# Attention with mixed heads and a routed feed-forward: value rows spread by transfers, one fused norm, softmax scaling two units behind

## The chip, the cores and the metric

One core of a Trainium2 chip runs the whole kernel. The metric is the device time of one execution in microseconds (us). Engines are named as in the profile: PE and PEld (TensorE and its weight loads), DVE (VectorE), ACT (ScalarE), POOL (GpSimd), SP (SyncE, which here only issues transfers).

## What is computed

For 32 images: 196 patches become tokens, 77 text tokens follow, so N = 273 tokens of 128 features. Then one attention block with 8 heads whose logits and whose probabilities are mixed over the heads, and one feed-forward block in which each token goes to 2 of 8 experts.

```python
h = concatenate([patches(x) @ w_tok.T + b_tok, txt], axis=1)        # 32 x 273 x 128
q, k, v = heads(layernorm(h) @ w_qkv.T + b_qkv)
q, k = rope2d(q), rope2d(k)
logits = einsum('bhij,gh->bgij', q @ k.T * 16 ** -0.5, w_pre)
attn = einsum('bhij,gh->bgij', softmax(logits), w_post)
h = h + merge(attn @ v) @ w_out.T + b_out
xn = layernorm(layernorm(h)) * ln_g + ln_b
conf, top_i = top_2(softmax(xn @ Wg))
o = gelu(xn @ W1[e] + b1[e]) @ W2[e] + b2[e]                         # the two chosen e
h = h + layernorm(layernorm(h + sum(conf * o))) * out_g + out_b
```

Everything is float32.

## The kernel before, in words

Five engine programs are written out by hand and meet at semaphores. The first stage is attention with the choice of experts. Each program runs `step(i, par)` for image i, and a step has nine slots u = 0 to 8, one for each unit. A unit is two blocks of 128 score rows: 4 heads by 32 tokens make a block, 2 head groups by 9 token blocks make 18 blocks. `par` is i mod 2.

For unit u: PE computes the scores into one of two pairs of PSUM banks (`scores`, L1133, which waits until the exponentials of unit u - 2 have left that pair). DVE takes the negated row maxima (`row_max`, L832). ACT computes the exponentials and their sums (`exps`, L635). DVE inverts the sums (`row_sums`, L827), ACT multiplies the rows by them (`scaled`, L644), DVE transposes them in 32 by 32 blocks (`turn`, L844), and PE multiplies them by the values (`weighted`, L1150), two of 18 blocks in a slot. `done_before(i, u, lag)` names the unit that lies `lag` slots back: `scaled` runs one slot after its `exps`, `turn` two slots after.

Between these, each slot carries work of other images, set by `if u == ...` lines in the four `step` functions: tokens of image i + 2 (`tok`, `token_stats`, `norm1`, `normed`), queries, keys and values of image i + 1 (`xn_T`, `normedT`, `queries`, `keys`, `rope_mul`, `swap`, `rope_add_q`, `q_scale`, `vproj`, `values`), the output projection and second norm of image i - 2 (`proj`, `residual`, `norm2`, `normed2`, `kept2`, `xhat`, `x2T_`, `gate`), and the choice of experts and the scatter of rows of image i - 3 (`top`, `experts`, `shares`, `rank`, `place`, `scatter`).

The value rows are needed on 128 partitions, as 4 copies (one for a head) of 32 tokens. Before, ACT writes the transposed normed tokens four times (`normedT`, L659, 1152 columns), and `vproj` multiplies them in 9 matmuls of 128 rows, three groups of three in slots 6, 8 and 1. After each group DVE multiplies the PSUM result by `w_post` for both head groups (`values`, L820). The second norm is a norm of a norm: POOL computes the first factor (`norm2`), ACT applies it (`normed2`, L675), POOL computes the second (`kept2`), ACT applies that (`xhat`, L685).

SP's queue in a step: the store of `H1`, two transfers that swap halves for the queries, the text rows, two for the keys, the next image's pixels. On every engine a waiting instruction holds what stands behind it.

After attention come a table of tiles, 76 expert tiles, and the sums of the two experts with the last norm (`slots`). The change doesn't touch these but for where `b2` is loaded.

## Time and profile before

| what | value |
|---|---|
| three runs, median (lowest to highest) | 1351.06 us (1350.53 to 1357.54) |
| the profiled execution | 1348.94 us |
| its span in the profile | 1347.0 us |
| PE, PEld busy | 1165.0, 984.4 us |
| DVE, ACT, POOL busy | 985.2, 999.3, 782.7 us |
| chain that ended last | PE 49%, DVE 24%, issue 11%, ACT 8%, POOL 6% of the span |

The span runs from the first to the last instruction that the profiler saw; the execution's own time is 1.9 us longer. Busy shares are means over stages with different limits, so the attention stage has to be read by itself. A line such as `L644 ACT` is line 644 of the kernel on ScalarE; a wait names the instruction that waited and the one that released it.

### The profile page before, as it was taken

What the parts mean: (1) busy time and instruction counts of PE and PEld (TensorE: products, weight loads), DVE (VectorE), ACT (ScalarE), POOL (GpSimd) and SP (SyncE); (2) the same over time, 40 slices, a digit from 0 to 9 for tenths busy, and PEclk for the clock granted to TensorE, in tenths of its full rate; (3) what the DMA queues carried; (4) which work ended last, traced back from release to release, by engine and by line L of the source; (5) the groups of instructions that cost most, each with busy time, mean ns of one, the idle gap of its engine ahead of it and who ended that gap; (6) DMA issues with size and microseconds to landing.
All of it is one profiled execution on the core that took longest, in us unless ns stands there. A gap on an engine that the chain in (4) does not pass through costs nothing.

```text
span 1347.0 us, 29403 instructions
## 1 busy us (share of the span) xinstructions
PE 1165.0 (86%) x7082; PEld 984.4 (73%) x7083; DVE 985.2 (73%) x3131; ACT 999.3 (74%) x2880; POOL 782.7 (58%) x1585
## 2 busy tenths in 40 slices
PE   5888999899989999899989999984499999997774
PEld 4777777777777777777777777763499999995321
DVE  3778788888888888878888888863466666664665
ACT  1588888888888888888888888883255555553776
POOL 2113655665566665665566565667466666665766
PEclk8899999999999999999999999987699999998998
DMA  7111211112111211112111211100322222222663
GB/s 274 29 35 40 60 52 50 47 49 63 46 51 47 64 45 47 47 48 62 46 51 47 64 47 32 30 22 28 87 82 76 81 77 80 81 82 78 185 183 108
DMA packets 79436, 91.72 MB, mean 68 GB/s; under 512 B 13252, under 2 KB 69695, under 8 KB 78994
## 3 DMA queue, kind: packets, MB, share of 16 engines
q1 hardware_dynamic: 67504, 66.48, 17.4%
q0 software_dynamic: 11008, 19.06, 4.6%
q10 hardware_dynamic: 866, 5.55, 1.1%
q8 instruction: 20, 0.33, 0.1%
q14 instruction: 38, 0.31, 0.1%
HBM read 51.94 MB, written 30.64 MB: 61 GB/s over the span
## 4 chain that ended last, share of the span: by engine, by line
PE 49%; DVE 24%; issue 11%; ACT 8%; POOL 6%; DMA 2%; DVEq 1%; SPq 0%; ACTq 0%; POOLq 0%
PE PS L1133 10%; PE PS L1281 10%; PE PS L1150 7%; DVE turned L844 6%; PE PS L1082 6%; DVE bst L774 3%; PE PS L1268 3%; PE PS L1269 3%; PE PS L1270 3%; DVE nmax L832 2%; DVE VP L820 2%; ACT E L635 2%; PE PS L1115 2%; ACT qs L625 2%; PE PS L1256 1%
## 5 line engine op out<-in xcount | busy, mean ns | idle before, releaser
L1133 PE MATMUL PS<-kT,qs 128*128 128x273 f32 x1152 | 324.0, 404 | 58.7 <-ACT qs L625 54.2
L644 ACT ACTIVATE E<-E,rsum 128x273 f32<-128x273 f32 x576 | 269.0, 515 | 106.8 <-DVE rsum L827 106.6
L1150 PE MATMUL PS<-turned,VP 128*128 128x273 f32 x1152 | 315.8, 397 | 8.4 <-ACT oT L653 3.0
L1133 PEld LDWEIGHTS PS<-kT,qs 128*128 128x128 f32 x1152 | 206.5, 192 | 98.1 <-issue 49.3
L635 ACT ACTIVATE E<-PS,nmax 128x273 f32<-128x273 f32 x576 | 270.0, 473 | 5.0 <-DVE nmax L832 4.6
L1150 PEld LDWEIGHTS PS<-turned,VP 128*128 128x128 f32 x1152 | 217.1, 191 | 65.3 <-DVE VP L820 11.2
L832 DVE TENSOR_REDUCE nmax<-PS 128x2 f32<-128x546 f32 x288 | 206.2, 716 | 25.7 <-PE PS L1133 23.4
L544 POOL DMA_INDIRECT dram_routed<-xr,slu x192 | 190.8, 994 | 55.4 <-issue 55.4
L844 DVE STREAM_TRANSPOSE turned<-E 128x576 f32<-128x576 f32 x288 | 221.4, 769 | 0.0
L585 POOL DMA_INDIRECT dram_results<-arena,du x152 | 156.7, 1031 | 63.3 <-issue 62.3
L1281 PE MATMUL PS<-w2s,VP 128*128 x1216 | 147.7, 275 | 0.0
L734 ACT ACTIVATE VP<-PS,b1f 128x256 f32<-128x256 f32 x304 | 119.2, 474 | 33.8 <-PE PS L1270 33.8
L1281 PEld LDWEIGHTS PS<-w2s,VP 128*128 128x128 f32 x1216 | 142.2, 192 | 0.0
L625 ACT ACTIVATE qs<-qT,small 128x288 f32<-128x288 f32 x256 | 132.9, 521 | 8.7 <-POOL qT L454 8.7
L820 DVE TENSOR_TENSOR VP<-PS,small 128x768 f32<-128x768 f32 x96 | 91.3, 951 | 28.9 <-PE PS L1115 28.9
L635 ACT ACTIVATION_READ_ACCUMULATOR E<-PS,nmax 128x1 f32 x576 | 111.1, 193 | 0.0
L827 DVE RECIPROCAL rsum<-esum 128x2 f32<-128x2 f32 x288 | 44.5, 155 | 89.9 <-ACT E L635 89.7
L1082 PEld LDWEIGHTS PS<-wtok,arena 128*98 128x98 f32 x768 | 97.9, 171 | 12.0 <-issue 1.3
L725 ACT CAST rounded<-PS 128x256 fp32r<-128x256 f32 x76 | 28.3, 372 | 104.4 <-PE PS L1256 104.4
L1082 PE MATMUL PS<-wtok,arena 128*98 128x128 f32 x768 | 102.8, 280 | 0.3 <-DVE rc L812 0.2
L1268 PE MATMUL PS<-rounded 128*128 128x256 f32 x304 | 92.9, 305 | 0.2 <-issue 0.2
L495 POOL TENSOR_TENSOR ed<-ed,one 98x3 f32<-98x3 f32 x32 | 6.2, 193 | 143.8 <-ACT ed L690 143.8
(156 smaller groups left out, 2159.6 us busy)
## 6 DMA issues: line engine op xcount, KB each, us to landing
arena<-in_x SPq DMA_DIRECT2D x32, 588.0 KB, 3.8
arena<-dram_routed SPq DMA_DIRECT2D x76, 144.0 KB, 2.4
swapped<-rsn SPq DMA_DIRECT2D x128, 72.0 KB, 2.0
turned<-dram_results SPq DMA_DIRECT2D x32, 196.0 KB
dram_h<-H SPq DMA_DIRECT2D x32, 147.0 KB
w1hl<-dram_h SPq DMA_DIRECT2D x32, 147.0 KB
out<-VP SPq DMA_DIRECT2D x32, 98.0 KB
dram_routed<-xr,slu POOLq DMA_INDIRECT x192, 2.4
```

The source lines that it names most:

```text
L544: g_.indirect_dma_start(out=routed, out_offset=bass.IndirectOffsetOnAxis(ap=slu[0:rows, par, k, t:t + 1], axis=0), in_=xr[0:rows, par, t, ...
L585: g_.indirect_dma_start(out=results.rearrange("n (k d) -> (n k) d", k=2), out_offset=bass.IndirectOffsetOnAxis(ap=du[:, u, h, :], axis=0), ...
L625: nc.scalar.activation(qs[:, g // HR, :, g % HR, :], qT[:].rearrange("p (b n) -> p b n", b=NB), ACT.Copy, scale=wpre[:, g:g + 1]).then_inc ...
L635: nc.scalar.activation(E[:, u % EB, t, 0:N], PS[:, 2 * ((par + u) % 2) + t, 0:N], ACT.Exp, bias=nmax[:, u, t:t + 1], accum_out=esum[:, u, ...
L644: last = nc.scalar.activation(rows, rows, ACT.Copy, scale=rsum[:, u, t:t + 1])
L832: v.tensor_reduce(nmax[:, u], PS[:, b0:b0 + 2, 0:N], AX.X, ALU.max, negate=True).then_inc(S["max"], 1)
L844: v.transpose(to, E[:, u % EB]).then_inc(S["probsT"], 1)
L1082: last = mm(PS[0:R, MA, t * D:(t + 1) * D], xt[:, p, q, t * R:(t + 1) * R], wtok[:, q, :], start=(q == 0), stop=(q == QP - 1))
L1133: last = mm(PS[:, 2 * ((par + u) % 2) + t, 0:N], qs[:, g, block].rearrange("p a n -> p (a n)"), kT[:, par, 0:N], start=True, stop=True)
L1150: last = mm(PS[:, ACC, 0:N], VP[:, par, m // NB, m % NB, :], TA[:, par, m // NB, m % NB, 0:N], start=(m == 0), stop=(m == 2 * NB - 1))
L1268: mm(o, whi[:, cols], xhi[:, u % 2], start=True, stop=False)
L1281: last = mm(o, GT[:, u % 2, c, h * 128:(h + 1) * 128], w2s[:, bass.ds(e * FH + c * D, D)], start=(c == 0), stop=(c == FC - 1))
```

## The change

The names L... below are lines of the changed kernel where it is quoted, and lines of the kernel before elsewhere.

- **Values.** `vproj` runs once, in slot 7: three matmuls of 96 token rows instead of nine of 128. ACT copies the result to SBUF (`kept_values`, slot 8, 96 by 384). SP spreads it with twelve transfers (`spread_values`, first in the step; each moves 32 partitions with three pieces of 128 floats). DVE multiplies the spread rows by `w_post` for the first head group (`values_low`, slots 4 and 5, 384 and 768 columns), POOL for the second (`values_high`, slots 5 to 7, 384 columns each). `xnT` is written once (288 columns). The buffer of the spread rows later holds `b2`, which SP loads at the end of attention instead of ACT's queue at the start.
- **Second norm.** POOL computes both factors at once (`norm2`, one power over 6 columns instead of two over 3), and ACT applies the product in three activations (`xhat`); `normed2` and its buffer are gone.
- **Order.** `scaled` runs two slots behind, `turn` three; `E` has 6 buffers instead of 3. ACT does `exps` before the other work of a slot, apart from `normedT` and `attn_out`, which stand first in slots 1 and 8. Its eight `q_scale` of an image move to slots 5, 6, 6, 7, 0, 1, 2, 2. DVE does `row_max` first, then `turn`, then `row_sums`. `rope_mul` of the keys, `tok`, `x2T_`, `gate`, `proj`, `top`, `experts`, `shares`, the scatters and `weighted` move by a slot or two.

```diff
-EB = 3
+EB = 6
+VT = NB // 3
...
-        b2c = sb("b2c", [128, NE * D])
+        spread = sb("spread", [128, NB * D])
+        vrep = spread[:].rearrange("p (b d) -> p b d", b=NB)
+        b2c = spread[:, 0:NE * D]
...
+            def spread_values(j):
+
+                sp.wait_ge(S["v_sb"], j + 1)
+                sp.wait_ge(S["vp_low"], j + 1)
+                sp.wait_ge(S["vp_high"], j + 1)
+                for n in range(VT):
+                    for a in range(HR):
+                        sp.dma_start(vrep[a * KB:(a + 1) * KB].rearrange("p (r n) d -> p r n d", n=VT)[:, :, n],
+                                     vsb[n * KB:(n + 1) * KB]).then_inc(S["swap_v"], 16)
+
             def step(i, par):
+                if here(i):
+                    spread_values(i)
...
+            def values_high(b, par, r):
+
+                pool.wait_ge(S["swap_v"], 16 * VT * HR * (b + 1))
+                if not below(b, 2):
+                    pool.wait_ge(S["av_ps"], NU * (b - 1))
+                done = g_.tensor_tensor(VP[:, par, 1, 3 * r:3 * r + 3], vrep[:, 3 * r:3 * r + 3],
+                                        wpost[:, 1].unsqueeze(1).broadcast_to([128, 3, D]), ALU.mult)
+                if r == 2:
+                    done.then_inc(S["vp_high"], 1)
...
+                g_.tensor_tensor(nm2[:], mv2[:, :, 0], mone[:], ALU.mult)
+                g_.tensor_tensor(tv2[:, 0], mv2[:, :, 1], epsT[:], ALU.add)
+                g_.tensor_scalar(tv2[:, 1], mv2[:, :, 1], 1.0 + EPS, EPS * EPS, ALU.mult, ALU.add).then_inc(st, 1)
+                pool.wait_ge(st, 2 * b + 1)
+                g_.tensor_tensor(nr2[:, 0:2], tv2[:], mhalf[:].unsqueeze(1).broadcast_to([R, 2, NT]), ALU.pow
+                                 ).then_inc(st, 1)
+                pool.wait_ge(st, 2 * b + 2)
+                g_.tensor_tensor(nr2[:, 2:4], nr2[:, 0:2], nm2[:].unsqueeze(1).broadcast_to([R, 2, NT]), ALU.mult
+                                 ).then_inc(S["rstd2"], 1)
...
-                    if u == 1 and here(i - 3):
+                    if u == 0 and here(i - 3):
                         shares(i - 3)
                         both_masks(i - 3)
+                    if u == 1 and here(i - 3):
                         routed_columns(i - 3, 1 - par)
                     if u == 2 and here(i - 2):
                         norm2(i - 2)
@@ -559,18 +580,18 @@
                         hb(i, par)
                     if u == 3 and here(i + 1):
                         rope_add_q(i + 1)
-                    if u == 3 and here(i - 2):
-                        kept2(i - 2)
                     if u == 4 and here(i - 3):
                         place(i - 3, 1 - par)
-                    if u == 5 and here(i + 1):
+                    if u == 4 and here(i + 1):
                         rope_add_k(i + 1, 1 - par)
-                    if u == 5 and here(i - 3):
-                        scatter(i - 3, 1 - par, 0)
                     if u == 7 and here(i + 2):
                         norm1(i + 2)
+                    if u in (5, 6, 7) and here(i):
+                        values_high(i, par, u - 5)
+                    if u in (5, 6, 7) and here(i - 3):
+                        scatter(i - 3, 1 - par, u - 5, 1)
                     if u == 8 and here(i - 3):
-                        scatter(i - 3, 1 - par, 1)
+                        scatter(i - 3, 1 - par, 3, 3)
...
+                nc.scalar.copy(xnT[:], PS[:, MA, 0:NPAD]).then_inc(S["xnT_sb"], 1)
+
+            def kept_values(b):
+                act.wait_ge(S["v_ps"], b + 1)
+                if not below(b, 1):
+                    act.wait_ge(S["swap_v"], 16 * VT * HR * b)
+                nc.scalar.copy(vsb[:], PS[0:VT * KB, MC, 0:3 * D].rearrange("p (r d) -> p r d", r=3)
+                               ).then_inc(S["v_sb"], 1)
...
+                    last = nc.scalar.activation(xr[:, par, t, 0:D], H1[:, t, :], ACT.Identity, bias=nr2[:, 3, t:t + 1],
+                                                scale=nr2[:, 1, t:t + 1])
...
-                    if u == 7 and here(i - 1):
+                    if u == 1 and here(i + 1):
+                        normedT(i + 1)
+                    if u == 8 and here(i - 1):
                         attn_out(i - 1)
-                    j, before = done_before(i, u, 1)
+                    j, before = done_before(i, u, 2)
                     if here(j):
-                        scaled(j, before)
-                    if u < HR and here(i):
-                        q_scale(i, HR + u)
-                    if u >= NU - HR and here(i + 1):
-                        q_scale(i + 1, u - (NU - HR))
+                        scaled(j, par if u >= 2 else 1 - par, before)
                     if here(i):
                         exps(i, par, u)
-                    if u == 1 and here(i + 1):
-                        normedT(i + 1)
-                    if u == 1 and here(i - 3):
-                        gap_exp(i - 3)
+                    if u < 3 and here(i):
+                        q_scale(i, HR + u)
+                    if u == 2 and here(i):
+                        q_scale(i, HR + 3)
                     if u == 3 and here(i - 2):
-                        normed2(i - 2)
-                    if u == 4 and here(i - 2):
                         xhat(i - 2, par)
-                    if u == 6 and here(i - 2):
+                    if u in (5, 6) and here(i + 1):
+                        q_scale(i + 1, u - 5)
+                    if u in (6, 7) and here(i + 1):
+                        q_scale(i + 1, u - 4)
+                    if u == 5 and here(i - 2):
                         x2_T(i - 2)
+                    if u == 8 and here(i + 1):
+                        kept_values(i + 1)
+                    if u == 8 and here(i - 2):
+                        gap_exp(i - 2)
...
+            def values_low(b, par, first, last):
+
+                dve.wait_ge(S["swap_v"], 16 * VT * HR * (b + 1))
                 if not below(b, 2):
-                    dve.wait_ge(S["av_ps"], NU * (b - 2) + (6, 8, 9)[r])
-                v.tensor_tensor(VP[:, par, :, 3 * r:3 * r + 3],
-                                PS[:, MC, 0:3 * D].rearrange("p (b d) -> p b d", b=3).unsqueeze(1).broadcast_to(
-                                    [128, NG, 3, D]),
-                                wpost.unsqueeze(2).broadcast_to([128, NG, 3, D]), ALU.mult).then_inc(S["vp"], 1)
+                    dve.wait_ge(S["av_ps"], NU * (b - 1))
+                done = v.tensor_tensor(VP[:, par, 0, first:last], vrep[:, first:last],
+                                       wpost[:, 0].unsqueeze(1).broadcast_to([128, last - first, D]), ALU.mult)
+                if last == NB:
+                    done.then_inc(S["vp_low"], 1)
...
+                    if here(i):
+                        row_max(i, par, u)
+                    j, before = done_before(i, u, 3)
+                    if here(j):
+                        turn(j, par if u >= 3 else 1 - par, before)
                     j, before = done_before(i, u, 1)
                     if here(j):
                         row_sums(j, before)
-                    if here(i):
-                        row_max(i, par, u)
-                    j, before = done_before(i, u, 2)
-                    if here(j):
-                        turn(j, par if u >= 2 else 1 - par, before)
-                    if u == 0 and here(i - 3):
-                        top(i - 3)
-                        experts(i - 3)
                     if u == 1 and here(i - 2):
                         residual(i - 2, par)
                     if u == 2 and here(i + 1):
                         rope_mul(i + 1, 0)
-                    if u == 2 and here(i):
-                        values(i, par, 2)
+                    if u == 3 and here(i + 1):
+                        rope_mul(i + 1, 1)
...
+                    if u == 4 and here(i):
+                        values_low(i, par, 0, 3)
+                    if u == 5 and here(i):
+                        values_low(i, par, 3, NB)
+                    if u == 6 and here(i + 2):
                         token_stats(i + 2, par)
+                    if u == 7 and here(i - 2):
+                        logits(i - 2)
+                        top(i - 2)
                     if u == 8 and here(i + 2):
                         normed(i + 2, par)
-                    if u == 8 and here(i + 1):
-                        values(i + 1, 1 - par, 1)
                     if u == 8 and here(i - 2):
-                        logits(i - 2)
+                        experts(i - 2)
...
-            def vproj(b, r):
-
-                if r == 0:
-                    pe.wait_ge(S["rope_k"], b + 1)
-                else:
-                    pe.wait_ge(S["vp"], 3 * b + r)
-                for n in range(3):
-                    last = mm(PS[:, MC, n * D:(n + 1) * D], xnT[:, 3 * r + n].rearrange("p a n -> p (a n)"),
+                    pe.wait_ge(S["v_sb"], b)
+                mm(PS[:, MC, 0:NPAD], wqkv[:, D:2 * D], xnT[:], start=True, stop=True).then_inc(S["k_ps"], 1)
+
+            def vproj(b):
+
+                pe.wait_ge(S["rope_k"], b + 1)
+                for r in range(3):
+                    last = mm(PS[0:VT * KB, MC, r * D:(r + 1) * D], xnT[:, r * VT * KB:(r + 1) * VT * KB],
                               wqkv[:, 2 * D:3 * D], start=True, stop=True)
                 last.then_inc(S["v_ps"], 1)
...
-                    if u < 7 and here(i - 1):
-                        weighted(i - 1, 1 - par, u + 2)
+                    if u == 8 and here(i):
+                        weighted(i, par, 0)
+                    if u < 8 and here(i - 1):
+                        weighted(i - 1, 1 - par, u + 1)
                     if u in (1, 2, 3, 4) and below(i, 1) and i == 0:
                         shifted_bias(u - 1)
-                    if u == 1 and here(i):
-                        vproj(i, 2)
+                    if u == 0 and here(i + 1):
+                        xn_T(i + 1)
                     if u == 1 and here(i + 1):
-                        xn_T(i + 1)
-                    if u == 1 and here(i - 2):
-                        proj(i - 2)
+                        queries(i + 1)
                     if u == 2 and here(i + 1):
-                        queries(i + 1)
-                    if u == 3 and here(i - 3):
+                        keys(i + 1)
+                    if u == 2 and here(i - 3):
                         rank(i - 3)
-                    if u == 4 and here(i + 1):
-                        keys(i + 1)
-                    if u in (4, 5, 6) and here(i + 2):
-                        tok(i + 2, par, u - 4)
-                    if u == 6 and here(i + 1):
-                        vproj(i + 1, 0)
+                    if u in (3, 4, 5) and here(i + 2):
+                        tok(i + 2, par, u - 3)
+                    if u == 4 and here(i - 2):
+                        x2T_(i - 2, par)
                     if u == 6 and here(i - 2):
-                        x2T_(i - 2, par)
-                    if u == 8 and here(i + 1):
-                        vproj(i + 1, 1)
-                    if u == 8 and here(i - 2):
                         gate(i - 2)
+                    if u == 7 and here(i + 1):
+                        vproj(i + 1)
+                    if u == 8 and here(i - 1):
+                        proj(i - 1)
```

ScalarE, slots 1 to 3 of an image, before (`E<-E,rsum` is `scaled`, `qs` is `q_scale`, `E,esum` is `exps`, `xnT` is `normedT`, `ed` is `gap_exp`, `y` is `normed2`):

```order
L644 ACTIVATE E<-E,rsum 128x273 x2
L625 ACTIVATE qs<-qT,small 128x9x32
L635 ACTIVATE E,esum<-PS,nmax 128x273 x2
L659 COPY xnT<-PS 128x1152
L690 ACTIVATE ed<-dl 98x3
L644 ACTIVATE E<-E,rsum 128x273 x2
L625 ACTIVATE qs<-qT,small 128x9x32
L635 ACTIVATE E,esum<-PS,nmax 128x273 x2
L644 ACTIVATE E<-E,rsum 128x273 x2
L625 ACTIVATE qs<-qT,small 128x9x32
L635 ACTIVATE E,esum<-PS,nmax 128x273 x2
L675 ACTIVATE y<-H,nr 98x128 x3
```

and in the changed kernel, `normedT` at the head of slot 1, up to the beginning of slot 4:

```order
L680 COPY xnT<-PS 128x288
L665 ACTIVATE E<-E,rsum 128x273 x2
L656 ACTIVATE E,esum<-PS,nmax 128x273 x2
L646 ACTIVATE qs<-qT,small 128x9x32
L665 ACTIVATE E<-E,rsum 128x273 x2
L656 ACTIVATE E,esum<-PS,nmax 128x273 x2
L646 ACTIVATE qs<-qT,small 128x9x32 x2
L665 ACTIVATE E<-E,rsum 128x273 x2
L656 ACTIVATE E,esum<-PS,nmax 128x273 x2
L702 ACTIVATE xr<-H,nr 98x128 x3
L665 ACTIVATE E<-E,rsum 128x273 x2
L656 ACTIVATE E,esum<-PS,nmax 128x273 x2
```

The exponentials of a slot now stand ahead of `q_scale`, the copy to `xnT` has a quarter of the columns, and `xr` comes from `H1` directly.

VectorE, slots 6 and 7 before (`H` by L788 and the rows behind it are `token_stats`), with the semaphores that each row waits for:

```order
L827 RECIPROCAL rsum<-esum 128x2 [waits exp]
L832 TENSOR_REDUCE nmax<-PS 128x2 [waits scores_ps]
L844 STREAM_TRANSPOSE turned<-E 128x18x32 [waits av_ps,probs]
L820 TENSOR_TENSOR VP<-PS,small 128x2x384 [waits av_ps,v_ps]
L827 RECIPROCAL rsum<-esum 128x2 [waits exp]
L832 TENSOR_REDUCE nmax<-PS 128x2 [waits scores_ps]
L844 STREAM_TRANSPOSE turned<-E 128x2x9x32 [waits av_ps,probs]
L788 TENSOR_TENSOR H<-PS,small 98x256 [waits hb,tok_ps]
L774 BN_STATS bst<-H 98x6 [waits h0,txt_loaded]
L774 BN_STATS bst<-H 98x6 x2
L777 COPY hold<-bst 98x1 [waits bn1]
L779 BN_AGGR mv<-bst 98x2 x3
```

and slots 6 and 7 in the changed kernel, in part:

```order
L854 TENSOR_REDUCE nmax<-PS 128x2 [waits scores_ps]
L866 STREAM_TRANSPOSE turned<-E 128x2x9x32 [waits av_ps,probs]
L849 RECIPROCAL rsum<-esum 128x2 [waits exp]
L810 TENSOR_TENSOR H<-PS,small 98x256 [waits hb,tok_ps]
L796 BN_STATS bst<-H 98x6 [waits h0,txt_loaded]
L796 BN_STATS bst<-H 98x6 x2
L799 COPY hold<-bst 98x1 [waits bn1]
L801 BN_AGGR mv<-bst 98x2 x3
L854 TENSOR_REDUCE nmax<-PS 128x2 [waits scores_ps]
L866 STREAM_TRANSPOSE turned<-E 128x18x32 [waits av_ps,probs]
L849 RECIPROCAL rsum<-esum 128x2 [waits exp]
```

The reciprocal, which waits for the exponentials, has gone from the head of the slot to behind the maximum and the transpose, the product `VP` has left slot 6, and `token_stats` has come there from slot 7.

SyncE, one step before, and one step of the changed kernel:

```order
L350 DMA dram_h<-H 98x384
L344 DMA swapped<-rsn 64x288 x2
L332 DMA H<-in_txt 77x128
L344 DMA swapped<-rsn 64x288 x2
L324 DMA arena<-in_x 128x1176
```

```order
L355 DMA spread<-vsb 32x3x128 x12
L364 DMA dram_h<-H 98x384
L346 DMA swapped<-rsn 64x288 x2
L334 DMA H<-in_txt 77x128
L346 DMA swapped<-rsn 64x288 x2
L326 DMA arena<-in_x 128x1176
```

Twelve transfers stand ahead of the five that were there.

## Rows read from the trace of the kernel before

**Rows 1.** Windows view, 400 to 500 us: busy us of each engine, matmul clock, DMA share, GB/s

```profile
400.00:500.00 100.00, 91.37 (x517) 76.53 (x517) 82.23 (x243) 88.19 (x265) 62.81 (x143) 1.00 0.18 53
```

**Rows 2.** One line's instructions, the row maximum: ns min/median/max, first and last start

```profile
L832 DVE TENSOR_REDUCE nmax<-PS x288: 699/710/729, 31.0 to 909.2; 128x2 f32<-128x546 f32 x144
```

**Rows 3.** Waits of 300 to 700 us: us in total, times, longest

```profile
ACT E L644 <- DVE rsum L827: 44.6, 74, 0.8
DVE rsum L827 <- ACT E L635: 37.7, 43, 1.5
...
PE PS L1133 <- ACT qs L625: 24.5, 29, 1.5
```

**Rows 4.** Timeline of VectorE over one image: start us, us, line, operation

```profile
401.43 0.95 DVE L820 TENSOR_TENSOR VP<-PS,small 128x768 f32<-128x768 f32 x1
402.29 0.15 DVE L827 RECIPROCAL rsum<-esum 128x2 f32<-128x2 f32 x1
402.37 0.70 DVE L832 TENSOR_REDUCE nmax<-PS 128x2 f32<-128x546 f32 x1
402.99 0.77 DVE L844 STREAM_TRANSPOSE turned<-E 128x576 f32<-128x576 f32 x1
...
416.11 0.38 DVE L788 TENSOR_TENSOR H<-PS,small 98x256 f32<-98x256 f32 x1
...
417.60 0.13 DVE L827 RECIPROCAL rsum<-esum 128x2 f32<-128x2 f32 x1
...
429.78 0.16 DVE L827 RECIPROCAL rsum<-esum 128x2 f32<-128x2 f32 x1
```

**Rows 5.** Timeline of ScalarE over the same image

```profile
402.48 0.94 ACT L644 ACTIVATE E<-E,rsum 128x273 f32<-128x273 f32 x2 [0.47 <-DVE rsum L827]
403.32 0.52 ACT L625 ACTIVATE qs<-qT,small 128x288 f32<-128x288 f32 x1
403.75 0.47 ACT L635 ACTIVATE E<-PS,nmax 128x273 f32<-128x273 f32 x1
...
404.88 1.26 ACT L675 ACTIVATE y<-H,nr 98x128 f32<-98x128 f32 x3
...
408.03 0.98 ACT L685 ACTIVATE xr<-y,rr 98x128 f32<-98x128 f32 x3
...
426.02 1.10 ACT L659 COPY xnT<-PS 128x1152 f32<-128x1152 f32 x1
```

**Rows 6.** Timeline of TensorE over the same image

```profile
405.91 0.65 PE L1106 MATMUL PS<-xnT,wqkv 128*128 128x288 f32 x2
406.40 1.04 PE L1082 MATMUL PS<-wtok,arena 128*98 128x128 f32 x8
407.27 1.08 PE L1133 MATMUL PS<-kT,qs 128*128 128x273 f32 x4
408.19 1.08 PE L1150 MATMUL PS<-turned,VP 128*128 128x273 f32 x4
...
423.05 0.83 PE L1115 MATMUL PS<-wqkv,xnT 128*128 128x128 f32 x6
423.72 0.42 PE L1092 MATMUL PS<-small,xn 98*128 98x98 f32 x3
423.98 0.82 PE L1161 MATMUL PS<-small,oT 128*98 128x128 f32 x6
```

**Rows 7.** One line's transfers on SyncE (ns to issue, min/median/max)

```profile
L344 SPq DMA_DIRECT2D swapped<-rsn x128: 461/561/713, 20.1 to 873.8; - x128
```

**Rows 8.** DMA issues of the page: count, KB each, median us to landing

```profile
arena<-in_x SPq DMA_DIRECT2D x32, 588.0 KB, 3.8
...
swapped<-rsn SPq DMA_DIRECT2D x128, 72.0 KB, 2.0
```

**Rows 9.** Timeline near the start, VectorE with GpSimd idle, then with it busy

```profile
15.31 0.86 DVE L799 TENSOR_SCALAR xn<-H,mv,rs 98x128 f32<-98x128 f32 x3 [1.34 <-POOL rs L437]
...
28.60 1.00 POOL L446 TENSOR_TENSOR HB<-H,small 98x384 f32<-98x384 f32 x1
28.66 1.53 DVE L799 TENSOR_SCALAR xn<-H,mv,rs 98x128 f32<-98x128 f32 x3 [1.49 <-POOL rs L437]
```

More of the change, by code:

```diff
@@ L138, in early_fusion_kernel @@
         xn = sb("xn", [R, NT, D])
-        xnT = sb("xnT", [D, NB, HR, KB])
+        xnT = sb("xnT", [D, NPAD])
         rc = sb("rc", [D, 2, NPAD])
@@ L541, in scatter @@
                     carry_wait(par)
-                for t in range(NT):
+                for k, t in [divmod(n, NT) for n in range(first, first + count)]:
                     rows = R if t < 2 else TXT
@@ L668, in x2_T, with xhat @@
                                      ).then_inc(S["x2T_sb"], 1)
[L670 removed]
+            def xhat(j, par):
                 act.wait_ge(S["rstd2"], j + 1)
[L672 to L681 removed]
                 if not below(j, 2):
```

96 lines of the change are left out of this document (31 added, 65 removed).

## Prediction

> **What bounds the kernel now.** I read the windows view first, to see which engines are full in the attention stage: of 100 us PE is busy 91, ACT 88, DVE 82, POOL 63, at a full granted clock [rows 1]. Three engines are nearly full and none is quite. Then the period. The first and the last row maximum start at 31.0 and 909.2 us [rows 2], so two thirds of the 1347 us are 32 repetitions of one image. The reciprocal of one certain slot starts at 402.29 and at 429.78 [rows 4]: **one image takes 27.49 us**.
>
> Then the waits, to see what keeps three nearly full engines from being full. In 400 us, which are 400 / 27.49 = 14.55 images, ACT's `scaled` stood 44.6 us for the reciprocal, the reciprocal 37.7 us for the exponentials, and PE's scores 24.5 us for `q_scale` [rows 3]. Per image that is 3.1, 2.6 and 1.7 us. ACT's 88.19% of 27.49 us are 24.2 us of work; with 3.1 us of waiting it is 27.3. So ACT works or stands for the reciprocal, all the time.
>
> The two timelines show why. In a slot DVE's reciprocal stands first and waits for the exponentials of the slot before; ACT's `scaled` stands first in the next slot and waits for that reciprocal, and both queues are in order [rows 4, 5]. DVE and ACT therefore go slot by slot, and each slot lasts as long as the slower of the two, be it DVE with 1.5 us of `token_stats` (slot 7) or ACT with 1.2 us of `normed2` (slot 3). `q_scale` stands behind `scaled`, so PE waits for the same thing.
>
> **The change, part by part.** All sums are for one image.
>
> *Scaling two units behind.* `scaled` of unit u is issued after the exponentials of u + 1, and its reciprocal in between, behind a maximum and a transpose. Nothing asks for a result of its own slot any more, and 3.1 us of ACT's and 1.7 us of PE's waits lose their cause. The transpose comes one slot later; six buffers of `E` let `exps` go on as long as the transpose six units back is done, three slots before it is asked for.
>
> *ACT's work.* `xr`'s three activations become those that `y` had; the 1.0 us of `xr` goes. The copy to `xnT` falls from 1152 columns and 1.10 us to 288, which lies by `q_scale`'s 288 columns at 0.52: 0.6 less. The new copy of 384 columns lies between 0.47 (273 columns) and 1.10 (1152); I take 0.5 [rows 5]. ACT: 24.2 - 1.0 - 0.6 + 0.5 = **23.1 us**.
>
> *PE's work.* Six matmuls of `vproj` take 0.67 us (423.05 to 423.72) [rows 6]; three such groups become one: 1.3 us less.
>
> *DVE's work.* Three products of 0.95 us [rows 4] become one of 384 and one of 768 columns, 0.5 and 0.95: 1.4 us less. They read SBUF and not PSUM; below, that is weighed.
>
> *POOL's work.* Three products of 384 columns at 1.00 each, as the sum of 384 columns [rows 9]; the norm's small steps about cancel. 63% of 27.49 are 17.3 us [rows 1], so about 20.3 us. It stays below ACT's, but POOL is late in its step rather than idle. What waits for it: `normed` (a slot later), `xhat` (a good us of reserve) and the second half of `weighted`, three slots after `values_high`.
>
> *Twelve transfers.* SP needs 0.56 us for a transfer of 64 rows [rows 7], so 12 x 0.56 = 6.7 us, and the last lands 2.0 us later [rows 8]: 8.7 us after `kept_values` at the end of ACT's slot 8. `values_low` asks in slot 4, some 4 x 2.7 + 1.4 = 12.2 us after it, (a slot being 24.4 / 9 = 2.7), so 3.5 us are in reserve. By the count of rows (96, not 64) an issue would take 0.84 and the landing come after 12.1 us: just in time. The store and the swaps queue behind them; the first swap is ready some 2 x 2.7 + 1.4 + 0.5 = 7.3 us into the step, SP is free after 6.7 (or 10.1), and `q_scale` asks for it only in slot 5. I cost the transfers at nothing, behind this cover. Without it, each us of lateness stops DVE's `row_max` of slot 5 and with it everything, one us an image.
>
> *`b2`, the zeroing of `E`.* 512 KB move from the crowded start to the end of attention. There the pixels' 588 KB land in 3.8 us [rows 8]; POOL still scatters the last rows then, which covers it. Nothing; with its cover gone, 3.8 us once.
>
> **What sets the period then.** I follow a chain around the loop. PE, from `weighted(i, 0)` in slot 8 to the scores of slot 6: 13 groups of four matmuls at 0.92 (407.27 to 408.19) are 11.96; `proj` 0.67 as `vproj`; `xn_T` and `x2T_` 0.26 each; queries and keys 0.49 each; three `tok` at 0.87 each; `rank` 0.4 (an estimate from `xn_T`) [rows 6]. That is 17.1 us. The scores of slot 6 take 1.1 to their end [rows 6]. DVE's slot 6: reciprocal, maximum and transpose 1.39, `token_stats` 1.49 (416.11 to 417.60), then the maximum of unit 7 0.75 [rows 4]. ACT: `exps` 1.13 (403.75 to 404.88), `q_scale` 0.43, `attn_out` 0.47 at most, being a copy of 273 columns [rows 5]; then `weighted` of the next image may start. The sum is 17.1 + 1.1 + 2.9 + 0.75 + 2.0 = **23.9 us**. ACT's own 23.1 is below it, so this chain is the bound if nothing else waits.
>
> *One wait more.* Does DVE's product from SBUF collide with POOL? Near the start three `xn` took 0.86 us with POOL idle, and 1.53 with POOL's sum of 1.00 running beside them; DVE went on just after POOL had ended [rows 9]. Those are one-input instructions, and no row has a large two-input product from SBUF. So a `values_low` waits for 0 to 1.0 us; I take half, 0.5, since POOL's product of slot 5 is only sometimes in flight when DVE comes to its second one. The period is 23.9 + 0.5 = **24.4 us**.
>
> The Trainium skill ("SBUF — State Buffer", "Who interferes with whom") has a rule that speaks against the change: a DVE instruction with two SBUF inputs contends with a GpSimd instruction that reads SBUF, and the second to issue blocks for the whole of the first. By it the wait would be the full 1.0 and the period 24.9; the PSUM form of the kernel before is free of it. The trace agrees for `xn`, with 0.67 us lost, and has no case of the two-input form.
>
> **The sum.** 27.49 - 24.4 = 3.1 us an image. I count 31 of 32: in the first image DVE also rounds weights and PE computes a bias, which the change leaves. 31 x 3.1 = 96 us. The end of attention runs on POOL and is as long as before; the expert tiles are untouched. The profiled execution of 1348.94 would come to 1253. The median shown is 2.1 us above it, so the forecast is **1255 us**.
>
> **Rivals.**
> - *ACT is the bound* (period 23.1). For it: ACT has the most work of all, and half of DVE's wait may be too much. Against: the chain of 23.9 has no slack that I can see. 31 x 4.4 = 136 us less: 1215. Chance 0.10.
> - *DVE and POOL collide in full, in every image.* The wait is POOL's whole 1.0 [rows 9] and the period 24.9: 31 x 2.6 = 81 us less, 1270. For it: `values_low` and `values_high` wait for the same transfers and share slot 5. Against: POOL's product is the shorter part of its slot, beside a scatter. This is what the Trainium skill's rule above makes of the time. Chance 0.13.
> - *Part of the waiting stays.* Three engines with 22 to 23 us of work each, in order, still ask each other every slot, and POOL with its 20 us runs late in its step. At the far end all of the 27.49 - 24.2 = 3.3 us in which ACT did nothing before are still there: 23.1 + 3.3 = 26.4, 31 x 1.1 = 34 us less, 1317. For it: 14.55 images show it today. Against: its main cause, the reciprocal at the head of the slot, is gone. Chance 0.17.
> - *The transfers come late (slower).* The place is `values_low` in DVE's slot 4, with `row_max` of slot 5 behind it. It decides from an issue of (12.2 - 2.0) / 12 = 0.85 us on, and eats the whole gain from 0.85 + 3.1 / 12 = 1.1 us on. At 1.4 us, two and a half times a swap's 0.56 [rows 7], landing comes 6.6 us late: a period of 31.0 and 31 x 3.5 = 109 us more, 1460. For it: each of the 96 rows is a piece of 512 bytes, unlike anything in the trace. Against: swaps go out two in 1.1 us and land in 2.0. Chance 0.05.
> - *No change.* The engines' lighter work is taken up by lateness of that kind between 0.85 and 1.1 us an issue: 1255 to 1351, and only the end of it counts as the same. Chance 0.05.
>
> **How the numbers follow.** The forecast, a period of 23.8 to 24.7 and 1236 to 1264, has 0.50. The range of 8 in 10 adds the full collision, the lower half of "part of the waiting stays" (to 25.6, 1292) and the upper end of "ACT is the bound" (from 23.6): 1230 to 1295. About 0.5% is what a measurement of this kernel tells from no change. Faster by over that: 0.50 + 0.10 + 0.13 + 0.17 = 0.90. Within it: 0.05. Slower by over it: 0.05.
>
> **What would show it.** Right: `scaled` no longer waits for the reciprocal, PE's scores no longer for `q_scale`; a period between reciprocals of one slot of about 24.4; ACT busy some 95%; `values_low` not waiting for a transfer. The half us shows as `values_low` longer than 0.95 when POOL's product runs. Wrong: DVE standing at `values_low` for a DMA; POOL above 95% or named as what PE and ACT wait for; a period above 26.

## The result, and the profile after

The changed kernel takes **1257.18 us** (median of 4 runs, 1255.27 to 1272.34) against 1350.8 us of the kernel before beside it (1346.47 to 1357.54): a ratio of 0.932, with a 95% interval from 0.925 to 0.939. The forecast was 1255.

The windows view of the changed kernel answers to [rows 1]: busy us of PE, PEld, DVE, ACT and POOL, matmul clock, DMA share, GB/s.

```profile
0.00:60.00 60.00, 44.86 (x180) 39.13 (x182) 19.87 (x52) 14.49 (x42) 11.34 (x24) 0.70 0.47 161
...
400.00:500.00 100.00, 94.50 (x525) 78.20 (x524) 91.49 (x278) 90.59 (x284) 81.17 (x149) 1.00 0.31 80
```

PE is at 94.5%, DVE at 91.5, ACT at 90.6; POOL went from 63 to 81. GpSimd's sum `HB` comes once an image, and its starts in this profile, 254.8 and 773.6 us with 21 periods between them, give a **period of 24.70 us**. By the same rows the kernel before has 27.44. All periods below are taken so.

The row maximum [rows 2] and the waits of 300 to 700 us [rows 3], after. The stretch holds 400 / 24.70 = 16.2 images.

```profile
L854 DVE TENSOR_REDUCE nmax<-PS x288: 692/726/729, 30.2 to 834.6; 128x2 f32<-128x546 f32 x144
```

```profile
ACT E L656 <- DVE nmax L854: 35.0, 49, 1.3
POOL qT L471 <- DMA swapped<-rsn: 28.3, 16, 1.8
...
DVE nmax L854 <- PE PS L1151: 23.7, 40, 1.1
...
PEld PS L1121 <- ACT xnT L680: 16.6, 16, 1.5
PE PS L1169 <- ACT oT L674: 12.4, 16, 1.1
PE PS L1121 <- ACT xnT L680: 9.8, 16, 1.1
```

None of the three waits of [rows 3] is left: `scaled` (now L665) doesn't wait for the reciprocal, the reciprocal doesn't wait for `exps`, the scores don't wait for `q_scale`. New ones stand in their place. `exps` (L656) stands 35.0 / 16.2 = 2.2 us an image for the row maximum, and PE waits for two copies that stand behind `exps` in ACT's queue: `xnT` before the queries (L1121), `oT` before `weighted` of the next image (L1169).

ScalarE's timeline, slots 8 and 0, answers to [rows 5]:

```profile
416.44 0.49 ACT L656 ACTIVATE E<-PS,nmax 128x273 f32<-128x273 f32 x1 [0.74 <-DVE nmax L854]
...
417.38 0.46 ACT L686 COPY vsb<-PS 96x384 f32<-96x384 f32 x1
...
419.21 0.49 ACT L656 ACTIVATE E<-PS,nmax 128x273 f32<-128x273 f32 x1 [0.43 <-DVE nmax L854]
...
420.15 0.53 ACT L646 ACTIVATE qs<-qT,small 128x288 f32<-128x288 f32 x1
420.58 0.39 ACT L680 COPY xnT<-PS 128x288 f32<-128x288 f32 x1
```

`exps` of unit 0 (419.21) stands ahead of `q_scale` in its slot and waits; `q_scale`, whose `qT` GpSimd had written 15 us before (404.28), stands behind it, and `xnT` of slot 1 behind that. PE then starts its queries late, the second row of its timeline [rows 6]:

```profile
415.02 1.16 PE L1169 MATMUL PS<-turned,VP 128*128 128x273 f32 x4 [0.83 <-ACT oT L674]
...
421.02 0.75 PE L1121 MATMUL PS<-xnT,wqkv 128*128 128x288 f32 x2 [0.22 <-ACT xnT L680]
```

Two operations of VectorE's timeline [rows 4] are longer than their work, each beside one of GpSimd's. Ahead of the two rows stands the gap of two logits, `dl`, over the whole of the kernel before and of the changed one (ns min/median/max):

```profile
L870 DVE TENSOR_TENSOR dl<-m x32: 162/164/182, 120.7 to 939.3; 98x3 f32<-98x3 f32 x32
L892 DVE TENSOR_TENSOR dl<-m x32: 164/1024/1741, 117.7 to 862.9; 98x3 f32<-98x3 f32 x32
```

```profile
408.00 1.60 DVE L842 TENSOR_TENSOR VP<-spread,small 128x768 f32<-128x768 f32 x1
...
414.34 1.02 DVE L892 TENSOR_TENSOR dl<-m 98x3 f32<-98x3 f32 x1
```

```profile
405.04 0.65 POOL L544 TENSOR_TENSOR sl<-mk,pos 98x48 f32<-98x48 f32 x1
...
407.79 1.00 POOL L506 TENSOR_TENSOR VP<-spread,small 128x384 f32<-128x384 f32 x1
408.75 0.91 POOL L447 TENSOR_TENSOR holdp<-epsT 98x1 f32<-98x1 f32 x1
...
414.35 0.99 POOL L506 TENSOR_TENSOR VP<-spread,small 128x384 f32<-128x384 f32 x1
```

`values_low` (L842) starts 0.2 us after GpSimd's product and takes 1.60 us. `dl` (L892), three columns, takes 1.02 and ends with GpSimd's product, at 415.36 and 415.34 (their starts, 0.01 us apart, don't tell which was first). It goes the other way round too: a one-column step of GpSimd (L447) that took 0.19 at 406.74 takes 0.91 until `values_low` is done, and `sl` (L544), 0.29 in the kernel before, takes 0.65 beside `values_low`'s first piece.

Last the twelve transfers, on SyncE's timeline [rows 7]:

```profile
417.87 7.76 SPq L355 DMA_DIRECT2D spread<-vsb  x12
425.83 0.41 SPq L364 DMA_DIRECT2D dram_h<-H  x1
426.28 1.16 SPq L346 DMA_DIRECT2D swapped<-rsn  x2
```

They start with the end of `vsb`'s copy and hold SP's queue until 425.6; the swaps go out behind them, and GpSimd's `qT` waits 28.3 / 16.2 = 1.7 us an image for a swap. `values_low` waits for no transfer.

The profiled execution took 1272.34 us, 15 more than the median. Its clock in the first 60 us was 0.70, where the next section's repeat (1258.07 us) had 0.89; the periods differ by 0.06 us.

### The profile page after: what moved, and what is told of

It reads as the page before. It is cut to its first block, busy times and chain, and to the rows that moved or that the text cites. A ratio compares the mean times of both kernels' runs of the same rounds, so it can differ in the third digit from the quotient of the medians.

```text
span 1270.4 us, 28860 instructions
## 1 busy us (share of the span) xinstructions
PE 1123.3 (88%) x6698; PEld 942.1 (74%) x6699; DVE 973.2 (77%) x3099; ACT 947.1 (75%) x2816; POOL 887.0 (70%) x1585
## 4 chain that ended last, share of the span: by engine, by line
PE 52%; DVE 22%; issue 9%; ACT 7%; POOL 6%; DMA 2%; DVEq 1%; SPq 0%; ACTq 0%; POOLq 0%
PE PS L1151 11%; PE PS L1296 10%; PE PS L1169 9%; DVE turned L866 6%; PE PS L1103 5%; DVE nmax L854 5%; PE PS L1283 3%; PE PS L1285 3%; PE PS L1284 3%; DVE bst L796 2%; ACT E L656 2%; PE PS L1121 2%; POOL dram_routed L564 2%; DVE xn L821 2%; PE PS L1271 1%
## 5 line engine op out<-in xcount | busy, mean ns | idle before, releaser
L656 ACT ACTIVATE E<-PS,nmax 128x273 f32<-128x273 f32 x576 | 275.9, 488 | 96.7 <-DVE nmax L854 91.5
L1169 PE MATMUL PS<-turned,VP 128*128 128x273 f32 x1152 | 316.7, 398 | 29.9 <-ACT oT L674 28.4
L1169 PEld LDWEIGHTS PS<-turned,VP 128*128 128x128 f32 x1152 | 217.0, 191 | 87.1 <-issue 39.7
L665 ACT ACTIVATE E<-E,rsum 128x273 f32<-128x273 f32 x576 | 270.7, 526 | 0.2 <-DVE rsum L849 0.2
L1151 PEld LDWEIGHTS PS<-kT,qs 128*128 128x128 f32 x1152 | 203.8, 194 | 36.8 <-ACT E L656 3.5
L646 ACT ACTIVATE qs<-qT,small 128x288 f32<-128x288 f32 x256 | 129.2, 533 | 8.6 <-POOL qT L471 8.6
L656 ACT ACTIVATION_READ_ACCUMULATOR E<-PS,nmax 128x1 f32 x576 | 116.7, 203 | 0.0
L1103 PE MATMUL PS<-wtok,arena 128*98 128x128 f32 x768 | 105.7, 285 | 0.3 <-DVE rc L834 0.2
L506 POOL TENSOR_TENSOR VP<-spread,small 128x384 f32<-128x384 f32 x96 | 104.1, 1086 | 1.1
L471 POOL TENSOR_TENSOR qT<-rc,swapped 128x288 f32<-128x288 f32 x32 | 26.6, 831 | 86.9 <-DMA swapped<-rsn 71.8
L1049 DVE TENSOR_TENSOR arena<-PS,spread 128x256 f32<-128x256 f32 x76 | 32.2, 424 | 70.6 <-PE PS L1296 70.6
```

The costliest lines, as they stand in the source:

```text
L646: nc.scalar.activation(qs[:, g // HR, :, g % HR, :], qT[:].rearrange("p (b n) -> p b n", b=NB), ACT.Copy, scale=wpre[:, g:g + 1]).then_inc ...
L656: nc.scalar.activation(E[:, (par * NU + u) % EB, t, 0:N], PS[:, 2 * ((par + u) % 2) + t, 0:N], ACT.Exp, bias=nmax[:, u, t:t + 1], accum_ou ...
L665: last = nc.scalar.activation(rows, rows, ACT.Copy, scale=rsum[:, u, t:t + 1])
L1103: last = mm(PS[0:R, MA, t * D:(t + 1) * D], xt[:, p, q, t * R:(t + 1) * R], wtok[:, q, :], start=(q == 0), stop=(q == QP - 1))
L1151: last = mm(PS[:, 2 * ((par + u) % 2) + t, 0:N], qs[:, g, block].rearrange("p a n -> p (a n)"), kT[:, par, 0:N], start=True, stop=True)
L1169: last = mm(PS[:, ACC, 0:N], VP[:, par, m // NB, m % NB, :], TA[:, par, m // NB, m % NB, 0:N], start=(m == 0), stop=(m == 2 * NB - 1))
```

## Experiments

My theory after the result: the lag of two is the gain, what keeps the period at 24.7 and not lower is the collision of VectorE with GpSimd and ScalarE's order, and the transfers are close to their limit. The rivals: the lighter work is the gain; ScalarE's work is the bound. The kernel before was run beside each call; its medians were 1354.2, 1350.2 and 1350.4 us.

**Once more, unchanged.**

> The changed kernel once more, beside the others of this call. All theories: 1250 to 1262 us, and a second trace. The profiled execution of the first trace was 1272, with a period of 24.8 us; if the period differs between executions, this one shows by how much (24.4 would fit the timed runs).

1261.31 us (1255.82 to 1272.38), ratio 0.934 [0.927, 0.941], period 24.76. One row of its windows view, beside the first one above:

```profile
0.00:60.00 60.00, 39.82 (x210) 33.14 (x212) 32.41 (x78) 23.71 (x70) 15.14 (x28) 0.89 0.50 172
```

210 matmuls in the first 60 us, where the execution above did 180. Of these two executions, the one near 1270 differs in its start and not in its attention stage.

**Scaling one behind again.**

```diff
-                    j, before = done_before(i, u, 2)
+                    j, before = done_before(i, u, 1)
                     if here(j):
-                        scaled(j, par if u >= 2 else 1 - par, before)
+                        scaled(j, par if u >= 1 else 1 - par, before)
```

and `row_sums` again first in VectorE's slot.

> The changed kernel with only the scaling put back one unit behind, the reciprocal at the head of VectorE's slot again; transpose three behind, values, norm and order as changed. Theory (the gain comes from taking the reciprocal out of the loop of every slot): a period of 26 to 26.5, 1300 to 1315 us. Rival (the gain comes from the work that was taken off the engines): 24.4 to 24.8 as before, 1250 to 1265 us.

1265.73 us (1264.78 to 1272.07), 0.935 [0.931, 0.940], period 25.07. The wait for the reciprocal is back (39.5 us in 80 times), that of `exps` for the maximum gone, and it costs 0.4 us an image. By this run alone the lag would be worth almost nothing. A later run shows why that reading was wrong.

**The kernel before, with the lag of two alone.** `scaled` 2 and `turn` 3 behind, `row_max` first, `E` with 6 buffers, `weighted` and `attn_out` a slot later, `b2` loaded into `E`'s place after attention (six buffers did not fit otherwise).

```diff
-EB = 3
+EB = 6
...
-                    if u == 7 and here(i - 1):
+                    if u == 8 and here(i - 1):
                         attn_out(i - 1)
-                    j, before = done_before(i, u, 1)
+                    j, before = done_before(i, u, 2)
...
```

> The kernel before with only the scaling two and the transpose three units behind, six buffers of E (b2 loaded into E after attention, to make room), and the weighted sums a slot later; values on TensorE and VectorE, two norms and ScalarE's order as before. Theory: more than half of the gain, a period of 25.3 to 26, 1285 to 1305 us. Rival (work): under 15 us of gain, 1335 to 1350 us.

1310.69 us (1307.67 to 1313.09), 0.968 [0.963, 0.973], period 26.26: 1.2 us an image less, between theory and rival. Its waits:

```profile
DVE nmax L834 <- PE PS L1136: 34.0, 41, 1.3
ACT E L637 <- DVE nmax L834: 32.3, 54, 0.9
```

ScalarE no longer waits for the reciprocal, but 32.3 / 15.2 = 2.1 us an image for the maxima, where it had stood 3.1.

**Twice the transfers.** Each in two halves of 16 partitions.

```diff
+                        for h in range(2):
+                            to, of = a * KB + h * KB // 2, n * KB + h * KB // 2
...
```

> The changed kernel with each of the twelve transfers in two halves of 16 partitions. An issue took 0.60 us in the trace of the changed kernel, the first one 12.0 us ahead of the first product that needs them. Theory (transfers are hidden until 12 us, then each us is paid): 24 x 0.6 + 2.0 = 16.4 us, 4.4 late, a period of about 29 and 1385 to 1400 us, slower than the kernel before. Rival (an issue of half the rows takes half the time, or lateness is absorbed by the next image): 1250 to 1275 us.

1440.49 us (1439.98 to 1453.39), 1.068 [1.061, 1.075], period 30.66. Waits of 300 to 700 us (13 images), and the windows view:

```profile
POOL qT L473 <- DMA swapped<-rsn: 105.6, 13, 8.2
ACT E L658 <- DVE nmax L856: 91.4, 53, 4.4
DVE VP L844 <- DMA spread<-vsb: 62.6, 13, 5.0
...
PE PS L1199 <- ACT x2T L696: 54.8, 13, 4.4
```

```profile
400.00:500.00 100.00, 87.26 (x442) 72.42 (x441) 68.86 (x221) 74.73 (x233) 62.38 (x119) 0.90 0.26 63
```

The slower case is real, and slower than the theory's 1385 to 1400: `values_low` stands 62.6 / 13 = 4.8 us an image for a transfer, at its place in slot 4, and everything behind it. The period grew by 5.9. This trace also shows when the last transfer lands: its issue ends at 439.33, and the waiting `values_low` starts at 440.71, 1.4 us later. An issue of 16 partitions takes what one of 32 does (medians 0.594 and 0.599 us), so the number of transfers counts, not their size. The clock fell too, to 0.90 in this stage: PE stood 4.06 us for `x2T` until 414.54, and from 415 to 420 us the granted clock was 0.50, the 1.2 GHz level.

**The gap with one input.** `dl` as a subtraction of a scalar for each row.

```diff
-                v.tensor_tensor(dl[:], m8[:, :, 1], m8[:, :, 0], ALU.subtract).then_inc(S["logit_gap"], 1)
+                for t in range(NT):
+                    last = v.tensor_scalar(dl[:, t:t + 1], m8[:, t, 1:2], m8[:, t, 0:1], None, ALU.subtract)
+                last.then_inc(S["logit_gap"], 1)
```

> The changed kernel with the difference of the two best logits (VectorE, slot 7, 98 by 3, two inputs in SBUF) as three instructions with one input and a scalar per row. In the changed kernel's trace it takes 1.0 to 1.7 us, from 0.16 before, each time beside GpSimd's product of the values. Theory (it waits for GpSimd's read and lies on the chain): back to some 0.3 us, 0.7 to 0.9 us an image, 1228 to 1238 us. Rival (it isn't on the chain, or one input waits as well): 1250 to 1260 us.

1242.65 us (1239.97 to 1249.67), 0.921 [0.917, 0.925], period 24.16. The same numbers, in an instruction that takes one SBUF tensor (its line's ns, min/median/max):

```profile
L893 DVE TENSOR_SCALAR dl<-m x96: 203/206/215, 103.5 to 831.2; 98x1 f32<-98x1 f32 x96
```

Never over 0.215, and 0.46 for the three one behind the other, where `dl` in the changed kernel took 0.164 to 1.741. Against the two traces of the changed kernel (24.70 and 24.76) the collision at `dl` cost 0.5 to 0.6 us an image; the time fell less than the theory's 1228 to 1238.

**The scatter ahead of GpSimd's product** in slots 5 to 7, two lines exchanged.

> The changed kernel with GpSimd's scatter ahead of its product of the values in slots 5 to 7, nothing else. The products that collide in slots 5 and 7 then come 1.3 us later. Theory (the collision is a matter of what runs at the moment): both collisions, 0.65 and 0.85 us, go or move to places that are not on the chain, 1220 to 1240 us. Rival: they hit another two-input instruction, or the norm of the tokens comes later, 1250 to 1270 us.

1265.82 us (1259.06 to 1273.12), 0.937 [0.934, 0.941], period 24.96: theory fell. `dl` still took 0.94 us in the mean of 300 to 700 us and `values_low`'s second product 1.37; `exps` waited longer. This order does not keep the engines apart.

**More work for ScalarE.** Three activations of 98x128 in slot 4, into a buffer that nothing reads.

> The changed kernel with three more activations of 98 by 128 on ScalarE in slot 4 (some 1.2 us an image; their result goes to a buffer that nobody reads). Theory (the chain through TensorE and VectorE is the bound, ScalarE stands 2.2 us an image for maxima): at most 0.6 us an image, 1257 to 1275 us. Rival (ScalarE is the bound): 1.2 us an image, 1290 to 1296 us.

1262.6 us (1257.68 to 1271.03), 0.934 [0.930, 0.938], period 24.76, with ScalarE at 93.9%. Some 1.3 us of added work cost at most 0.1 us. ScalarE's work is not the bound.

**`q_scale` ahead of `exps`,** which puts ScalarE's slot back into the order it had.

```diff
-                    if here(i):
-                        exps(i, par, u)
                     if u < 3 and here(i):
                         q_scale(i, HR + u)
...
                     if u in (6, 7) and here(i + 1):
                         q_scale(i + 1, u - 4)
+                    if here(i):
+                        exps(i, par, u)
```

> The changed kernel with the eight q_scale of an image ahead of the exponentials of their slots again, as in the kernel before. Theory (the chain runs from the maximum of slot 7 over the exponentials and q_scale to attn_out; q_scale then fills the wait for the maximum): 0.3 us an image less, 1245 to 1257 us. Rival (the exponentials' place ahead of the other work is what feeds the next scores): 0.4 us or more lost in four or more slots, 1275 to 1300 us.

**1229.8 us** (1227.7 to 1245.15), 0.911 [0.907, 0.914], period 23.68: 1.0 us an image, more than expected. Windows and waits (16.9 images in the stretch):

```profile
400.00:500.00 100.00, 98.27 (x549) 81.51 (x547) 92.17 (x299) 94.80 (x297) 85.25 (x155) 1.00 0.33 86
```

```profile
DVE nmax L854 <- PE PS L1151: 22.0, 37, 0.9
ACT E L656 <- DVE nmax L854: 14.1, 48, 0.5
...
PE PS L1169 <- ACT oT L674: 5.7, 17, 0.4
```

`exps` waits 14.1 us and not 35.0; PE's waits for `oT` halve, that of its matmuls for `xnT` is gone. On ScalarE's timeline `q_scale` fills the time in which `exps` had stood:

```profile
407.83 0.93 ACT L665 ACTIVATE E<-E,rsum 128x273 f32<-128x273 f32 x2
408.66 0.53 ACT L646 ACTIVATE qs<-qT,small 128x288 f32<-128x288 f32 x1
409.20 0.49 ACT L656 ACTIVATE E<-PS,nmax 128x273 f32<-128x273 f32 x1
```

**Both edits,** `q_scale` ahead and `dl` with one input.

> All q_scale ahead of the exponentials, and the gap of the logits with one SBUF input. Theory (what the two edits win is the same time: with the scales ahead, the gap no longer lies beside POOL's product, 0.17 us, and PE is 98.3% busy): no more than the scales alone, median 1222 to 1233, period 23.5 to 23.7. Rival (the gains add, 1.1 + 0.6 us an image): 1208 to 1218, period 23.1 to 23.2.

1238.1 us (1229.89 to 1243.7), 0.914 [0.911, 0.918], period 23.70. The period is at the edge of the theory's range, the time above it: what the two win is in part the same time. With `q_scale` ahead, `dl` no longer lies beside GpSimd's product (0.164 us in the mean of 300 to 700 us), so that the second edit had nothing left to win. Read the other way: with `dl` out of the collision on both sides, the order is worth 24.16 - 23.70 = 0.5 us, and by that difference the other half of the 1.0 is the collision that went with it. PE, busy 98.2%, is by that figure the bound by now; no run tests this.

**`q_scale` ahead, scaling one behind.**

> All q_scale ahead of the exponentials, and the scaling one unit behind as in the kernel before, with the row sums first in DVE's slot: of the change only the lighter work is left on the softmax's engines. Theory (without three nearly full engines' old work the wait for the reciprocal is nearly free, as it was with the exponentials ahead: 0.3 us an image): 1230 to 1245, period 23.7 to 24.1. Rival (the lag of two pays, and the order of ScalarE's slot hid it, since scaled of one behind holds q_scale and the exponentials behind it): 1265 to 1295, period 24.8 to 25.8, with scaled waiting for the reciprocal.

1267.1 us (1264.26 to 1270.62), 0.939 [0.935, 0.942], period 24.90. The rival held:

```profile
ACT E L665 <- DVE rsum L849: 36.0, 91, 0.7
DVE rsum L849 <- ACT E L656: 32.9, 50, 1.0
```

With the lag of two this kernel has 23.68, so the lag is worth 1.2 us an image, as in the kernel before (there with the transposes, the buffers and `weighted` moved as well, which stay moved here). In the second experiment it looked worthless because the order hid it: with one behind, ScalarE's wait is at `scaled`, ahead of `exps` and `q_scale` alike, and their order matters little (24.90 against 25.07); with two behind, the wait is at `exps`, and what stands behind it matters.

**The kernel before, with `exps` ahead of `q_scale`.** Two blocks exchanged, and nothing else of the change.

> The kernel before, with the exponentials ahead of q_scale in ScalarE's slots, and nothing else of the change. Theory (the order costs PE its queries and keys a half us later wherever it stands, 0.5 to 1.1 us an image): 1365 to 1388. Rival (in the kernel before q_scale stands behind a wait for the reciprocal anyway, and the exponentials that DVE asks for go sooner): 1330 to 1352.

1450.59 us (1448.13 to 1456.05), 1.075 [1.071, 1.079], period 30.79. Theory's direction, three times its size (13 images):

```profile
DVE nmax L832 <- PE PS L1133: 59.9, 58, 2.6
PEld PS L1133 <- ACT E L635: 50.0, 26, 2.5
PE PS L1133 <- ACT qs L625: 47.8, 26, 2.4
...
ACT E L635 <- DVE nmax L832: 30.8, 52, 1.1
```

One queue feeds the next: `exps` waits for the maximum, the maximum for the scores, the scores for `q_scale`, and that stands behind `exps`. The change has the new order without this wait of the scores; it issues the last `q_scale` of each head group, which the group's first scores need, a slot earlier (7 and 2, from 8 and 3). Granted clock in this stage was 0.95, so part of the 3.4 us an image is clock.

**`q_scale` ahead, GpSimd's products one slot later** (6 to 8).

> All q_scale ahead of the exponentials, and POOL's three products of values one slot later (slots 6 to 8), away from DVE's products of slots 4 and 5. Theory (PE, 98.3% busy, is the bound by now: what DVE gets back from the collision is worth nothing): 1222 to 1233, period 23.5 to 23.7, DVE's product of 768 columns back from 1.6 to 0.95 us. Rival (DVE's products still set the time): 1208 to 1220. A third way: POOL's later products meet the gap of the logits or the last values come late for PE: 1235 to 1255.

1241.86 us (1234.47 to 1247.65), 0.919 [0.915, 0.923], period 23.90. `values_low`'s second product is back to 0.98 us in the mean of 300 to 700 us, from 1.41, but `dl` meets GpSimd again (median 0.61, from 0.16). Nothing is won, and 0.2 us an image lost: the third way.

So, in period per image, one step after another: 27.44 before; 24.90 with the lighter work and its new slots; 23.68 with the lag of two as well; 24.70 with `exps` ahead. **Two parts of the change win 2.5 and 1.2 us, the third gives back 1.0.** The version without it is the fastest measured, 1229.8 us. The first step holds the six buffers and the later transposes and `weighted` too, and no run parts the lighter work from its new slots: what each is worth of the 2.5 stays open.

## Why the prediction came out as it did

The time (1255 against 1257) and the period (24.4 against 24.7) came close. Not each step did: two errors stood against each other, so the closeness is in part luck.

- **The waits for the reciprocal and for `q_scale`**: gone, as the prediction put it. They were not won whole: 3.1 us of ScalarE's waiting became 2.2 for the maxima, and the lag is worth 1.2 us. The sentence that failed is "Nothing asks for a result of its own slot any more": `exps` still asks for the maximum of its own slot, and that for the scores. The rival "part of the waiting stays" had that mechanism, and too high a price.
- **The missing step: ScalarE's order.** The prediction lists the order in the change and gives it no price; only the 0.43 us of `q_scale` between `exps` and `attn_out` in its chain comes from it. It costs 1.0 us an image, the collision at `dl` that comes with it included. `exps` is what ScalarE waits at in the trace of the changed kernel (35.0 us in 400), and the change puts it ahead of `q_scale`, whose inputs are there.
- **The chain of 23.9** ran from `weighted` over PE to slot 6. The chain of waits in the trace is a neighbour: the maxima of slots 5 to 8 on VectorE, then `exps` and `q_scale` of slot 0, `xnT` of slot 1, the queries, PE to slot 5. The handover by `oT` that the prediction has is there too (12.4 us in 400). Without the new order the period is 23.68, where the prediction's sum without that `q_scale` gives 24.4 - 0.4 = 24.0. So 0.3 too much there stood against 1.0 - 0.4 = 0.6 too little for the order.
- **TensorE's own work** was never added up. The prediction takes 1.3 us off it and calls ScalarE's the most of all. By its own rows PE had 91.37% of 27.49 = 25.1 us, and 25.1 - 1.3 = 23.8 would be left, above ScalarE's 23.1; the rival "ACT is the bound", with a period of 23.1, had no room. Measured are 94.50% of 24.70 = 23.3 us, and 98.27% of 23.68 = 23.3 us in the version without the new order, where PE hardly stands any more.
- **The collision**: predicted at `values_low`, 0.5 us. Means of 300 to 700 us are 0.65 and 1.33 for its two pieces, 0.5 in sum over 0.53 and 0.95. But `dl` lost more, 1.23 in the mean against 0.16 in the kernel before, and was not foreseen; it cost 0.5 to 0.6 us of the period. The Trainium skill ("SBUF — State Buffer", "Who interferes with whom") says that a VectorE instruction with two SBUF inputs and a GpSimd instruction that reads SBUF exclude each other, and that the second to issue blocks. The traces agree, both ways round: 1.60 and 1.02 us on VectorE, 0.65 and 0.91 on GpSimd. The rule had to be asked of every two-input instruction on VectorE, the small ones too, and the prediction asked it of the new one alone. The prediction's sentence that the trace has no case of the two-input form is wrong: `dl` was in it, undisturbed, never over 0.182 us. Nor does `xn` bear out that rule, since it has one such input, as the prediction itself says.
- **VectorE's work**: 1.4 us less was right as work. 91.49% of 24.70 is 22.6 us, as before, since the collisions gave it back.
- **ScalarE**: 90.59% of 24.70 is 22.4 us, not 23.1; `vsb` took 0.46 (0.5 predicted), `xnT` 0.39 (0.5). Of the 1.8 us less, these and `xr` explain 1.2; the rest I did not find. The forecast "busy some 95%" missed: it is 91%. "ACT is the bound" is refuted by the run with more work.
- **GpSimd**: 81.17% of 24.70 is 20.0 us; 20.3 predicted.
- **The transfers** were hidden, as costed, with less in reserve than 3.5 us. They issue from 417.87 to 425.63, the last lands 1.4 later, if it takes what it took in the run with twenty-four (the prediction took the swaps' 2.0), and `values_low` asks at 429.49: 2.5 us in reserve. An issue took 0.60, not 0.56 and not 0.85. Twelve more cost 12 x 0.60 - 2.5 = 4.7 by that reserve, and `values_low` stood 4.8 for them; the period grew by 5.9, with the lower clock in the difference. Pieces of 512 bytes were not unlike anything in the trace before: the text rows are 77 of them, issued in 0.31 us (L332).
- **`b2` and the end**: from the last maximum to the end of the span 437.8 us before, 435.8 after. Nothing, as costed.
- **From period to time**: 31 x (27.44 - 24.70) = 85 of the 94 us. In the repeat, first to last maximum takes 791.0 us, in the kernel before 878.2 [rows 2]: 87 of the 91 us between these two executions. The other 4 lie ahead of and behind the 32 images.

## What to carry to other kernels

In an in-order queue, put work whose inputs are there ahead of the instruction that waits, and judge an order together with the place of the wait: the same exchange cost 3.4, 1.0 and 0.2 us an image in three versions of this kernel (the first with a lower clock, the second with a collision that came along). When work moves to GpSimd, look in each slot it lands in for every VectorE instruction with two SBUF inputs, even one of three columns. An edit tried on one version alone can look worthless because another edit hides it, so try it on both sides of that other edit.

## What the runs showed of the hardware

- `dl`, three columns, went from 0.16 to a median of 1.02 us, and at most 1.74, beside a GpSimd product of 1.00.
- A power of six columns on GpSimd took 1.35 us, one of three 0.88: the fused norm's one power saves 0.4 us and not a whole one.
- SyncE took 0.6 us to issue a transfer between SBUF places, of 32 partitions or 16.
- The same kernel started with a granted clock of 0.70 or 0.89 in its first 60 us, and the two executions came out 14 us apart. What decides it I don't know.
- In the two slowest versions the granted clock left the full 2.4 GHz in the attention stage (0.90 and 0.95 in the mean), and the scores' matmuls took 0.43 us instead of 0.40 in the mean of 300 to 700 us; at 0.50, four of them took 2.17 us instead of 1.08. In both, PE stood several us an image for one operand (54.8 / 13 = 4.2 and, in two places, 47.8 / 13 = 3.7).
